# VectorE in a causal attention: a job's low half moved ahead of the head output's low half

### What does this kernel compute?

```python
q = (x @ wq).reshape(b, s, H, HD)        # b = 2, s = 512, H = 16, HD = 128
k = (x @ wk).reshape(b, s, KV, HD)       # KV = 4
v = (x @ wv).reshape(b, s, KV, HD)
q = apply_rope(q, cos, sin)
k = apply_rope(k, cos, sin)
...
scores = jnp.einsum('bqhd,bkhd->bhqk', q, k) / np.sqrt(HD)
scores = jnp.where(causal[None, None], scores, jnp.finfo(scores.dtype).min)
probs = jax.nn.softmax(scores, axis=-1)
out = jnp.einsum('bhqk,bkhd->bqhd', probs, v).reshape(b, s, H * HD)
return out @ wo
```

### Which lines change?

In VectorE's program, the early jobs of a step are issued in one place for both attentions, ahead of the reciprocal of the cross-attention and of the low half of OT. In the cross-attention that is the place and the step (LAG is 0) that they had. In the causal attention they stood behind the low half of OT of the same step and now stand ahead of it; which jobs are done, and at which step, stays.

```diff
                     m = j - LOW_LAG
                     if m < NS and (m >= 0 or not first):
                         split_low(n - LOW_LAG, m % NS, step_of(m, last)[1])
-                    if not causal:
-                        jobs(h, b, j, first, last, 0)
+                    jobs(h, b, j - LAG, first, last, 0)
                     if not causal and j < NS:
                         reciprocal(n, j)
                     m = j - TAIL - VLAG
...
                         nc.vector.scalar_tensor_tensor(out=OT[mb][:, 1, mg, :], in0=psO[:, :], scalar=1.0 / PSCALE,
                                                        in1=OT[mb][:, 0, mg, :], op0=ALU.mult,
                                                        op1=ALU.subtract).then_inc(o_lo, 1)
-                    if causal:
-                        jobs(h, b, j - LAG, first, last, 0)
                     jobs(h, b, j, first, last, 1)
```

### What does the profiler show before the change?

How to read it: one execution, slowest core, us unless ns; L and a number is a source line. 1 busy time by engine, 2 the same in 40 slices (tenths; PEclk the granted TensorE clock), 3 DMA queues, 4 the chain that set the end, 5 groups by cost and what they waited for, 6 DMA issues and landing times. The chain is left out here.

```text
span 1399.2 us, 24596 instructions
## 1 busy us (share of the span) xinstructions
PE 1307.8 (93%) x7941; PEld 711.9 (51%) x7941; DVE 1024.4 (73%) x1966; ACT 809.3 (58%) x1464; POOL 372.4 (27%) x605
## 2 busy tenths in 40 slices
PE   7988999999999999998897999999878999999993
PEld 4444444444444444444344555555445556666771
DVE  5847777777777777777788888788778565566676
ACT  5437566666666666666547666665754444345552
POOL 5402010111101020201367565564346000000025
PEclk9999999999999999999999999999988999999997
DMA  8618676767575757678435453535565865677653
GB/s 257 173 69 157 113 152 113 150 112 151 108 154 105 156 106 157 120 152 157 97 117 76 75 141 69 133 66 108 105 183 194 265 200 176 218 239 241 226 151 122
DMA packets 447644, 205.13 MB, mean 147 GB/s; under 512 B 396864, under 2 KB 411200, under 8 KB 447552
## 3 DMA queue, kind: packets, MB, share of 16 engines
q1 hardware_dynamic: 444416, 195.62, 59.2%
q0 software_dynamic: 2560, 8.39, 1.8%
q10 hardware_dynamic: 576, 0.00, 0.0%
HBM read 87.38 MB, written 16.45 MB: 74 GB/s over the span
## 5 line engine op out<-in xcount | busy, mean ns | idle before, releaser
L1616 DVE SCALAR_TENSOR_TENSOR X<-xa_SC,xa_rs,X 128x1024 f16<-128x1024 f32 x128 | 164.3, 1284 | 98.5 <-issue 97.8
L1416 ACT ACTIVATE X<-xa_SC,xa_rs 128x1024 f16<-128x1024 f32 x128 | 147.0, 1149 | 110.2 <-POOL xa_rs L1063 110.2
L1270 PE MATMUL xa_psS<-xa_KT,xa_QT 128*128 128x512 f16 x768 | 186.4, 379 | 6.0 <-DVE xa_mn L1658 4.6
L1282 PE MATMUL att_psO<-wide,xa_V 128*128 128x512 f16 x768 | 173.3, 383 | 8.1 <-DMA wide<-X 8.1
L1063 POOL TENSOR_SCALAR xa_rs<-xa_rc,flag 128x1 f32<-128x1 f32 x128 | 33.9, 265 | 517.9 <-DVE xa_rc L1609 517.9
L1658 DVE CUSTOM_DVE_ANT_0 xa_SC<-xa_psS,maskb 128x1024 f32<-128x1024 f32 x128 | 154.9, 1211 | 5.3 <-PE xa_psS L1270 2.4
L1438 ACT ACTIVATE xa_SC<-xa_SC,xa_mn 128x1024 f32<-128x1024 f32 x128 | 145.4, 1136 | 14.3 <-DVE xa_mn L1658 14.1
L1282 PEld LDWEIGHTS att_psO<-wide,xa_V 128*128 128x128 f16 x768 | 74.5, 98 | 103.3 <-issue 18.1
L1270 PEld LDWEIGHTS xa_psS<-xa_KT,xa_QT 128*128 128x128 f16 x768 | 73.4, 98 | 90.6 <-DVE xa_mn L1658 9.4
L2163 PE MATMUL rmoe_psG<-rmoe_XGT,W 128*128 128x352 f16 (+6 forms) x768 | 108.4, 291 | 2.1 <-DVE rmoe_XGT L2271 2.1
L1438 ACT ACTIVATE sa_SC<-sa_SC,sa_mn 128x128 f32<-128x128 f32 (+3 forms) x128 | 71.4, 558 | 65.8 <-DVE sa_mn L1658 65.6
(11 more groups left out here) (326 smaller groups left out, 2327.4 us busy)
## 6 DMA issues: line engine op xcount, KB each, us to landing
first<-in_L_ffn_w_dram SPq DMA_DIRECT2D x12, 2048.0 KB, 11.6
W2raw<-in_L_ffn_w_dram SPq DMA_DIRECT2D x8, 2048.0 KB, 9.2
expert_rows_dram<-zeros SPq DMA_DIRECT2D x10, 512.0 KB, 5.1
xa_WPraw<-in_L_xattn_Wq_dram SPq DMA_DIRECT2D x8, 512.0 KB, 4.9
xa_WOraw<-in_L_xattn_Wo_dram SPq DMA_DIRECT2D x8, 512.0 KB, 4.6
first<-in_L_ffn_wq_dram SPq DMA_DIRECT2D x4, 1024.0 KB, 7.7
first<-in_L_ffn_wo_dram SPq DMA_DIRECT2D x4, 1024.0 KB, 5.7
first<-in_L_ffn_w_dram SPq DMA_DIRECT2D x8, 512.0 KB, 5.0
```

The costliest lines, as they stand in the source:

```text
L1270: last = nc.tensor.matmul(psS[j % NSC][:, c:c + cw], QT[b][:, hq, g, t * P:(t + 1) * P], KT[b][:, hk, c:c + cw], start=(q == 0), stop=(q = ...
L1282: last = nc.tensor.matmul(psO[:, c:], V[b][:, hv, blk, :], PT[g % NPT][:, blk, hp, c:], start=(blk + q == 0), stop=(blk == NBLK - 1 and q ...
L1416: nc.scalar.activation(PN[j % NPN][:, 0:w // P, 0, :], by_block(SC[j % NSC], w), ACT.Identity, scale=rs[:, j % 4:j % 4 + 1]).then_inc(norm ...
L1616: nc.vector.scalar_tensor_tensor(out=PN[j % NPN][:, 0:w // P, 1, :], in0=by_block(SC[j % NSC], w), scalar=rs[:, j % 4:j % 4 + 1], in1=PN[j ...
```

### What were the times without the change?

| | |
|---|---|
| median of 3 runs | 1400.66 us (1398.19 to 1401.12) |
| time of the profiled execution | 1401.12 us |
| its span | 1399.2 us |
| TensorE (PE) busy | 1307.8 us (93%) |
| VectorE (DVE) busy | 1024.4 us (73%) |
| ScalarE (ACT) busy | 809.3 us (58%) |
| GpSimd (POOL) busy | 372.4 us (27%) |

### Faster or slower?

New time over old: 1.0052, so slower.

The kernel with the change took 1408.51 us (median of 4 runs, 1406.62 to 1409.16) against 1400.57 us (4 runs, 1398.19 to 1401.12) in the same comparison. The ratio is 1.0052 with a 95% interval of 1.0038 to 1.0066, so it is slower by 5.3 to 9.2 us. Four more executions of the changed kernel on record took 1405.20 to 1408.32 us. The span of the profiled execution, 1419.8 us, is longer than any timed run: after the attention, between 1366 and 1400 us, TensorE's products for the experts and those behind them were held up and ran in part at a lower granted clock (0.73 from 1366 to 1391 us).

What follows compares the result with a forecast made beforehand. The prediction took TensorE to bound the causal attention: 4 x 1.9 + 2 x 0.8 = 9.2 us of late output products, less some 2 us from other waits, about +7 us. It forecast 1407.5 us, range 1401.5 to 1411.

Steps and rivals of the forecast that it cites:

- TensorE bounds the stage: Causal attention: TensorE is busy for all of 80 us in two neighbouring stretches, VectorE only for 83% of them.
- The moves at steps 2, 10 and 14 cost nothing: Causal attention: OT write 0.68 us later at 10 and 14, 2.08 us at 2, each several us before its user.
- At step 6 the first output product gets the delay: Causal attention: rotation goes ahead of the write completing the previous half; TensorE's output product waits for it, 1.9 us late.
- Four waits of 1.9 us and two of 0.8 us, 9.2 us: Six halves with a rotation at step 6: four with 0.93 us distance lose 1.9 us, two lose 0.8 us each.
- The stall comes back in each half: Causal attention: VectorE idles for TensorE again in every half (2.39 us at 875 us), so the stall isn't paid once.
- Other waits give back some 2 us: Causal attention: TensorE's few other waits, for weights and transposes, take back some 2 us, leaving about +7 us.
- 1407.5 us: Predicted time of the whole changed kernel, range 1401.5 to 1411, with a chance of 0.74 for slower.
- The other side: Causal attention: TensorE's lead, earlier freed banks and a hidden ScalarE wait leave 1400 us unchanged; chance of same 0.22.

### Why was the prediction right, and where its terms were off?

The main cause: in the causal attention, the low half of the head output at VectorE's step 6 completes the previous half's output, and TensorE's first output product at its step 9 waits for it. The change puts a rotation of three operations ahead of this write, and the write then starts 1.89 to 2.13 us later, counted from the scores that TensorE does ahead of that product. In four of the six halves TensorE had 0.13 us of room there or less, in the other two 0.98 and 1.37 us, and it had only 1.6 us of recorded idle time between 760 and 990 us. So it stands still once in each of the six halves, 8.76 us in the record. With only this step moved the kernel took 1407.24 us, 1.0055 of the kernel before (1.0038 to 1.0072); with only this step put back it took 1399.49 us, 1.0006 (0.9996 to 1.0016).

- *TensorE bounds the stage.* Right. It was busy for all of 80 us in two neighbouring stretches (VectorE for 84% of them, where the prediction says 83%), and the changed kernel shows the loss as idle time of TensorE in the same stretches, 1.84 and 0.87 us of 40 each, at a granted clock of 1.00 in both kernels.
- *The moves at steps 2, 10 and 14 cost nothing.* Right: with these three alone the time is that of before within 0.16%.
- *At step 6 the first output product gets the delay.* Right. VectorE does its work in the order in which it stands; the program gave it no way to do the ready write while the rotation ran. The Trainium skill, "PSUM — Partial Sum Buffer", section "Engine vs sequencer instructions", says that VectorE's queue is strictly first in, first out. The trace agrees: in the changed kernel the three rotation operations start at 858.08, 858.78 and 859.48, and the write only at 860.20, although the high half that it needs had been written by ScalarE by 858.15 (857.56 and 0.59). The same section of the Trainium skill says that a weight load can overlap running products. Here that is no help, as OT is the operand that is loaded: the load starts with the product at 861.13, after 2.16 us of idle time.
- *Four waits of 1.9 us and two of 0.8 us, 9.2 us.* The places and the pattern were right, and the size nearly so. From the starts, the four delays are 2.00, 2.03, 1.89 and 2.04 us and the two are 1.03 and 0.73 us, 9.7 us together; the record's idle times are 1.83, 1.88, 1.74 and 1.89 us, and 0.86 and 0.56 us. Most of the gap is the prediction's own rounding: 2.08 us of rotation less a room of 0.93 - 0.83 = 0.10 us is 1.98 us and not 1.9 us, and with it and 0.84 and 0.75 us for the other two its sum would have been 9.5 us. The room had been taken from a single waiting product, 0.83 us from the start of the write. At these products a waiting pair stands 0.79 us apart in the first and the sixth of these halves, which are written out, and 0.93 us or more in the second to fifth, which are run by a loop of two passes, so three of the four halves with a distance of 0.93 us had next to no room, and the first half had 0.13 us.
- *The stall comes back in each half.* Right in what it says, all six show it, but read from a row that doesn't show it. The prediction took the 2.39 us that VectorE idled up to the mask at 877.75 for a wait for TensorE, and for one in every half. The row names no releaser, the scores that this mask reads were through by 873.54, and it is the only row of this kind in the stage. The waits that do bear on it are others: between each two of the six places VectorE waited for TensorE's scores, for 1.20, 0.30, 0.60, 0.30 and 1.27 us (at 802.82, 841.87, 873.60, 921.58 and 961.07), so it never got ahead for good. The third of them and the scores of 873.21, in the kernel before:

```profile
873.21 0.33 PE L1270 MATMUL sa_psS<-CT,sa_QT 128*128 128x128 f16 x3
...
873.60 0.69 DVE L1658 CUSTOM_DVE_ANT_0 sa_SC<-sa_psS,causal 128x512 f32<-128x512 f32 x1 [0.60 <-PE sa_psS L1270]
```

- *Other waits give back some 2 us.* Right in kind and size: about 9.7 us of delay became 7.5 us of stage. The waits for weights and for transposes, 1.6 us in TensorE's rows between 760 and 990 us, are gone in the changed kernel, and the three halves in which they stood are those that lost less than the delay of their product. With the write behind only the first of the rotation's three operations the same return shows by itself: the products were 1.6 us late from the starts, with no loss of time that can be measured.
- *1407.5 us.* The measured 1408.51 us is 1 us above it. That it came so near is in part luck: the "some 2 us" of return was an estimate that no row gave a size for, and the rounding above took off 0.3 us.
- *The other side: TensorE's lead absorbs the late write, and freed banks and a hidden wait for ScalarE's half help.* It didn't hold. With the write behind one operation the ratio is 1.0003 (0.9992 to 1.0013), but three products were late by 0.5 us all the same, so the lead absorbed the delay only in the two halves with more room; elsewhere what hid it was the return from other waits. Behind two operations the ratio is 1.0029, behind three 1.0052. The jobs moved ahead at the other steps, which free their banks earlier, brought nothing that shows. The hidden wait was there and small: in the kernel before, ScalarE's half was through at 855.38 and the write started at 855.42, 0.34 us after the operation ahead of it, where the rotation in the changed kernel starts 0.25 us after the same operation. That is some 0.1 us in each of the four halves of the loop, and nothing in the other two.

In the kernel before, three of the four products 0.93 us behind their write were probably held a little already. That is the distance of a waiting pair in the loop, and their weight load starts with the product or 0.01 us ahead of it (856.35 and 856.35), as at a product that waits, while it starts 0.11 us ahead at the products with 2 us of room (817.18 and 817.29). From the starts the hold was about 0.02 us: these products begin 1.16 us after their scores, and the ones with room 1.14 us. With step 6 put back, one of the three stood 1.27 us behind its write, and it too began 1.14 us after its scores.

### What carries over to other kernels?

Ask of each moved instruction on a side engine who waits for it next, and how long that user has been standing ready; an engine with 16% of idle time still delays the bottleneck when a 2 us job is put ahead of the one write that it needs. On an engine that does its work in program order, a write that completes a buffer for the bottleneck goes ahead of jobs whose users come later. The first part of a delay may be free, up to the room at that place and the waits of the bottleneck that it replaces. Here those other waits gave back about 2 us over six halves, and beyond that the loss followed the delay.

### What did the runs show of the hardware?

From the start of the 0.69 us write of VectorE to the start of the TensorE product that waits for it took 0.79 us in the two halves that stand outside the loop of two passes (779.20 to 779.99, 982.14 to 982.93), and 0.93 to 1.09 us in the four inside it (860.20 to 861.13, 942.24 to 943.17, 818.96 to 820.05). Whether it is the loop that makes the difference, and by what, was not tried. And a product's recorded idle time understates its delay by about 0.15 us where products follow each other closely, so a hold that small can't be seen in the idle column; it is read from the starts.
